# Routing of the dispatched feed-forward by sequence, with the slots zeroed two stages earlier

**Profiler page.** How to read it: one execution, slowest core, us unless ns; L and a number is a source line. 1 busy time by engine, 2 the same in 40 slices (tenths; PEclk the granted TensorE clock), 3 DMA queues, 4 the chain that set the end, 5 groups by cost and what they waited for, 6 DMA issues and landing times. The chain is left out here.

```text
span 1878.1 us, 25330 instructions
## 1 busy us (share of the span) xinstructions
PE 1521.0 (81%) x9201; PEld 930.5 (50%) x9222; DVE 1163.2 (62%) x2854; ACT 823.7 (44%) x1277; POOL 798.2 (42%) x835
## 2 busy tenths in 40 slices
PE   3677588899997999659998788979999999984094
PEld 2455455644444677424444567755554544533063
DVE  5656688568884775667885333257877778755002
ACT  4553244236664644425665343245545455430041
POOL 5441344512224855522223353335545556452633
PEclk8787699759997999857999889989999999996597
DMA  2000000100000000300000000000000000005123
GB/s 76 1 2 2 30 1 1 77 1 1 1 1 22 1 1 1 127 1 1 1 2 1 16 32 1 1 1 1 1 1 1 1 1 1 1 0 191 56 57 91
DMA packets 20827, 37.59 MB, mean 20 GB/s; under 512 B 1760, under 2 KB 18144, under 8 KB 19552
## 3 DMA queue, kind: packets, MB, share of 16 engines
q1 hardware_dynamic: 18656, 31.76, 4.9%
q0 software_dynamic: 2048, 4.21, 0.7%
HBM read 26.50 MB, written 9.47 MB: 19 GB/s over the span
## 5 line engine op out<-in xcount | busy, mean ns | idle before, releaser
L1859 DVE CUSTOM_DVE_ANT_0 s_masked_scores<-s_for_max,s_mask_qk 128x128 bf16<-128x128 f32 (+3 forms) x512 | 227.5, 487 | 63.4 <-PE s_for_max L1695 59.9
L2246 POOL TENSOR_TENSOR wbuf<-s_probs 128x1024 f32<-128x1024 f32 x64 | 152.1, 2377 | 206.9 <-ACT s_probs L2405 206.8
L1651 POOL TENSOR_SCALAR_AFFINE_SELECT s_probs<-s_probs 128x256 f32<-128x256 f32 x256 | 101.1, 408 | 312.3 <-ACT s_probs L1796 246.5
L2405 ACT ACTIVATE s_probs<-s_scores 128x1024 f32<-128x1024 f32 x128 | 132.3, 1034 | 201.8 <-PE s_scores L2327 201.8
L1140 POOL TENSOR_TENSOR s_hidden_lo<-s_hidden,s_hidden_hi 128x512 fp32r<-128x512 f32 x108 | 142.5, 1320 | 119.4 <-ACT s_hidden_hi L1251 119.2
L2447 DVE TENSOR_REDUCE s_negmax<-s_for_max 128x2 f32<-128x1024 f32 x126 | 152.1, 1207 | 21.2 <-PE s_for_max L2302 21.2
L1695 PE MATMUL s_for_max<-s_k_stack,s_q_stack 32*128 32x128 f32 (+3 forms) x512 | 137.9, 442 | 33.1 <-DVE s_max_wide L1859 26.8
L1695 PEld LDWEIGHTS s_for_max<-s_k_stack,s_q_stack 32*128 32x128 f32 x512 | 69.3, 205 | 169.5 <-DVE s_max_wide L1859 113.9
L2454 DVE RECIPROCAL s_recip<-s_pv_and_sums 128x128 f32<-128x128 f32 x128 | 116.7, 934 | 47.1 <-PE s_pv_and_sums L2353 47.1
L1796 ACT ACTIVATE s_probs<-s_scores 128x1024 f32<-128x1024 f32 x128 | 126.8, 1023 | 21.8 <-PE s_scores L1716 18.2
L2340 PE MATMUL s_pv_and_sums<-s_probs,s_v 128*64 128x512 f32 x512 | 123.9, 605 | 0.9 <-DVE wbuf L2462 0.9
(11 more groups left out here) (449 smaller groups left out, 3696.9 us busy)
## 6 DMA issues: line engine op xcount, KB each, us to landing
s_w<-extra SPq DMA_DIRECT2D x2, 2048.0 KB, 10.2
wbuf<-w SPq DMA_DIRECT2D x1, 3460.0 KB, 10.8
s_probs<-extra SPq DMA_DIRECT2D x1, 2898.0 KB, 9.6
wbuf<-w SPq DMA_DIRECT2D x1, 2888.0 KB, 14.6
wbuf<-w SPq DMA_DIRECT2D x1, 2124.0 KB, 8.4
dispatched<-s_empty_slots SPq DMA_DIRECT2D x1, 2064.0 KB, 16.6
s_rows<-dispatched SPq DMA_DIRECT2D x8, 258.0 KB
expert_rows<-s_empty_slots SPq DMA_DIRECT2D x1, 2048.0 KB, 22.1
```

The source lines that it names most:

```text
L1651: last = nc.gpsimd.affine_select(out=diag, in_=diag, compare_op=ALU.is_ge, fill=0.0, base=0, pattern=[[0, diag.shape[1]], [1, P]], channel ...
L1859: last = nc.vector.tensor_tensor_reduce(out=junk[:, m % 2, at:at + n], in0=p1[m % 2][:, at:at + n], in1=mask[:, S - n:S], scale=1.0, scala ...
L2246: nc.gpsimd.tensor_tensor(added[half], probs[:, g % 2, 2 * half, :, :], probs[:, g % 2, 2 * half + 1, :, :], ALU.add).then_inc(s_added, 1)
L2405: nc.scalar.activation(probs[:, g % 2, j, :, :], p2[:, :, :], ACT.Exp, scale=dh ** -0.5).then_inc(s_exp, 1)
```

**Timings so far.**

| | before |
|---|---|
| time, median of 3 | 1880.42 us (1876.57 to 1883.0) |
| time of the profiled execution | 1879.84 us |
| its span in the trace | 1878.1 us |
| granted TensorE clock, mean | 0.877 |
| PE / DVE / ACT / POOL busy | 1521.0 / 1163.2 / 823.7 / 798.2 us |
| first instruction of stage 7 | 1701.84 us |
| first and last scatter to the slots issued | 1739.54 and 1777.68 us |

**Reference program.**

```python
def _moe_forward(x, wg, w1, b1, w2, b2):          # E = 8, K = 2
    T = Bb * Ss                                   # 2048
    cap = int(K * CAP_FACTOR * ((T + E - 1) // E))   # 512 slots for each expert
    xt = x.reshape(T, Dd)
    scores = jax.nn.softmax(xt @ wg, axis=-1)
    gates_k, idx_k = jax.lax.top_k(scores, K)
    gates_k = gates_k / jnp.sum(gates_k, axis=-1, keepdims=True)
    masks = jax.nn.one_hot(idx_k, E, dtype=jnp.int32)
    m = jnp.transpose(masks, (1, 0, 2)).reshape(K * T, E)   # all first choices, then all second
    locs_full = jnp.cumsum(m, axis=0) - 1
    loc = jnp.sum(locs_full * m, axis=-1).reshape(K, T).T
    valid = (loc < cap).astype(xt.dtype)
    loc_c = jnp.clip(loc, 0, cap - 1)
    contrib = (xt[:, None, :] * valid[:, :, None]).reshape(T * K, Dd)
    disp = jnp.zeros((E, cap, Dd), xt.dtype)
    disp = disp.at[idx_k.reshape(-1), loc_c.reshape(-1)].add(contrib)
    h = jax.nn.relu(jnp.einsum('ecd,edh->ech', disp, w1) + b1[:, None, :])
    out = jnp.einsum('ech,ehd->ecd', h, w2) + b2[:, None, :]
    return jnp.einsum('tk,tkd->td', gates_k * valid, out[idx_k, loc_c])
```

**Modification.**

- In stage 5 GpSimd makes the empty rows, once it has done its work for the second sequence, and the two DMAs that clear the DRAM tensors are issued there. The tensors and the semaphore become shared.
- In stage 7 normalisation, router, choice and numbering go sequence by sequence (c = 0 to 3, 4 tiles each), and the indirect DMAs of the first choices of a sequence wait for that sequence alone. The 16 of the second choices come when all first choices are counted.
- The sums over tiles come out of further small products (`tri` and `ones`) with a running count beside them; the five doubling steps over `upto` go. The gates are worked out behind the indices.

```diff
 # stage 5, ternary_ffn
         def _(sp):
             sh.load_next(sp, stage)
+            if clear:
+                sp.wait_ge(s_empty, 3)
+                sp.dma_start(sh.disp[0:SLOTS7].rearrange("(p r) d -> p r d", p=P), empty[:, :, :]).then_inc(
+                    sh.slots_cleared, 16)
+                sp.dma_start(sh.outs[0:2 * T].rearrange("(p r) d -> p r d", p=P), empty[:, :, 0:D]).then_inc(
+                    sh.slots_cleared, 16)
+                sp.wait_ge(sh.slots_cleared, 32)
...
             for c in range(B):
+                if c == 2 and clear:
+                    nc.gpsimd.iota(empty_i[:, :], pattern=[[1, SLOTS7 // P]], base=T,
+                                   channel_multiplier=SLOTS7 // P).then_inc(s_empty, 1)
+                    nc.gpsimd.memset(empty[:, :, 0:D], 0.0).then_inc(s_empty, 1)
+                    pool.wait_ge(s_empty, 2)
+                    nc.gpsimd.tensor_copy(empty[:, :, D], empty_i[:, :]).then_inc(s_empty, 1)
                 if c + 1 < B:
                     ln.rstd_of(pool, c + 1)
...
 # stage 7, dispatched_ffn, GpSimd
+            ln.rstd_of(pool, 0)
             nc.gpsimd.memset(ones[:, :], 1.0).then_inc(s_const, 1)
...
+            pool.wait_ge(sh.slots_cleared, 32)
+            for c in range(B):
+                pool.wait_ge(s_idx, c + 1)
+                for t in range(c * TPC, (c + 1) * TPC):
+                    put(t)
+            pool.wait_ge(s_second, 1)
+            for t in range(NT):
+                put(NT + t)
...
 # TensorE
+            def count(c):
+                pe.wait_ge(s_chosen, c + 1)
...
+                ps, n = ps_count[c % 2], TPC * K16
+                flat = chosen[:, c * TPC:(c + 1) * TPC, :, :].rearrange("p t k e -> p (t k e)")
+                nc.tensor.matmul(ps[:, 0:n], tri[:, :], flat, start=True, stop=False, skip_group_check=True)
+                for i in range(1, TPC):
+                    nc.tensor.matmul(ps[:, i * K16:n], ones[:, :], flat[:, 0:n - i * K16], start=False,
+                                     stop=(i == TPC - 1), skip_group_check=True)
+                for i in range(TPC):
+                    last = nc.tensor.matmul(ps[:, n:n + K16], ones[:, :], flat[:, i * K16:(i + 1) * K16],
+                                            start=(i == 0), stop=(i == TPC - 1), skip_group_check=True)
+                last.then_inc(s_count, 1)
+
+            ln.turned(pe, 0)
+            route(0)
+            for c in range(1, B):
+                ln.turned(pe, c)
+                route(c)
+                count(c - 1)
+            count(B - 1)
...
 # VectorE: less_max(c) and choose(c) are the old steps on 4 tiles in place of 16
+            def keep(ts, k):
+                n = ts.stop - ts.start
+                us = slice(k * NT + ts.start, k * NT + ts.stop)
+                st.then(nc.vector.tensor_tensor(kept[:, ts, :], slot_of[:, ts, k, :], every(limit[:, :], n), ALU.is_lt))
+                st.then(nc.vector.tensor_tensor(kept[:, ts, :], kept[:, ts, :], chosen[:, ts, k, :], ALU.mult))
+                st.did(nc.vector.tensor_tensor(picked[:, ts, :], kept[:, ts, :], slot_of[:, ts, k, :], ALU.mult))
+                st.then(nc.vector.tensor_reduce(valid[:, us], kept[:, ts, :], AX.X, ALU.add))
+                st.did(nc.vector.tensor_reduce(where[:, us], picked[:, ts, :], AX.X, ALU.add))
+                st.then(nc.vector.scalar_tensor_tensor(out=gate[:, us], in0=valid[:, us], scalar=-1.0, in1=spare[:, us],
+                                                       op0=ALU.add, op1=ALU.mult))
+                st.then(nc.vector.tensor_tensor(where[:, us], where[:, us], gate[:, us], ALU.subtract))
+                return nc.vector.tensor_copy(idx[:, us], where[:, us])
+
+            def give_slots(c):
+                ts = slice(c * TPC, (c + 1) * TPC)
+                dve.wait_ge(s_count, c + 1)
+                within = ps_count[c % 2][:, 0:TPC * K16].rearrange("p (t k e) -> p t k e", t=TPC, k=top)
+                st.then(nc.vector.tensor_tensor(slot_of[:, ts, :, :], within, every(run[:, :, :], TPC), ALU.add))
+                st.did(nc.vector.tensor_tensor(run[:, :, :], run[:, :, :], ps_count[c % 2][:, TPC * K16:(TPC + 1) * K16].rearrange(
+                    "p (k e) -> p k e", k=top), ALU.add))
+                keep(ts, 0).then_inc(s_idx, 1)
+
+            ln.stats_of(dve, 0)
...
+            ln.scaled(dve, 0)
+            ln.stats_of(dve, 1)
...
+            ln.stats_of(dve, 2)
+            ln.stats_of(dve, 3)
+            less_max(0)
+            ln.scaled(dve, 1)
+            choose(0)
...
+            for c in range(B):
+                give_slots(c)
+                if c + 1 < B:
+                    less_max(c + 1)
+                if c + 2 < B:
+                    ln.scaled(dve, c + 2)
+                if c + 1 < B:
+                    choose(c + 1)
             st.wait()
+            st.then(nc.vector.tensor_tensor(slot_of[:, :, 1, :], slot_of[:, :, 1, :], every(run[:, 0, :], NT), ALU.add))
+            keep(slice(0, NT), 1).then_inc(s_second, 1)
...
-ROUTE_DISPATCH_STEPS = 36
+ROUTE_DISPATCH_STEPS = 96
```

More of the change, by code:

```diff
@@ L37, in cols @@
     return bass.ds(c * n, n)
+SLOTS7 = 2 * T
 class Steps:
@@ L78, in __init__ @@
         self.wsem = {s: ctx.enter_context(nc.semaphore(f"weights_loaded_{s}")) for s in weights}
+        if 7 in weights:
+            self.slots_cleared = ctx.enter_context(nc.semaphore("slots_cleared"))
+            self.disp = nc.dram_tensor("dispatched", [SLOTS7 + 2 * T, D + 1], F32, kind="Internal").ap()
+            self.outs = nc.dram_tensor("expert_rows", [2 * T + SLOTS7, D], F32, kind="Internal").ap()
     def sem(self, name):
@@ L1365, in ternary_ffn @@
         s_y, s_x = sem("y_summed"), sem("x_updated")
+        clear = 7 in sh.weights
+        if clear:
+            empty = sb("empty_slots", [P, SLOTS7 // P, D + 1])
+            empty_i = sb("empty_int", [P, SLOTS7 // P], mybir.dt.int32)
+        s_empty = sem("empty_slots_made")
         block = ctx.enter_context(nc.Block())
@@ L2484, in dispatched_ffn @@
     assert cap == S
-    GROUP = 4
+    GROUP, K16 = 4, top * n_exp
     with ExitStack() as ctx:
@@ L2492, in dispatched_ffn @@
         ps_y = [bank(f"y{i}") for i in range(2)]
-        ps_route, ps_count = bank("route"), bank("count")
+        ps_route, ps_count = [bank("route"), ps_up[0]], [bank("count"), ps_up[1]]
         ROW = D + 1
-        disp = nc.dram_tensor("dispatched", [slots + top * T, ROW], F32, kind="Internal").ap()
-        outs = nc.dram_tensor("expert_rows", [top * T + slots, D], F32, kind="Internal").ap()
+        disp, outs = sh.disp, sh.outs
+        assert slots == SLOTS7
         xn = sb("xn", [P, NT, ROW])
@@ L2499, in dispatched_ffn @@
         token_i = sb("token_int", [P, NT], mybir.dt.int32)
-        empty = sb("empty_slots", [P, slots // P, ROW])
-        empty_i = sb("empty_int", [P, slots // P], mybir.dt.int32)
         slot_i = sb("slot_int", [P, n_slot], mybir.dt.int32)
         slot = sb("slot", [P, n_slot])
+        slot_first = sb("first_slots", [P, n_exp])
         second = sb("second_choice", [P, n_exp, n_slot])
@@ L2514, in dispatched_ffn @@
         stat = sb("stat", [P, NT])
[L2515 to L2519, removed]
+        rank = sb("rank", [P, TPC, n_exp])
+        gt = sb("gt", [P, TPC, n_exp, n_exp])
+        eq = sb("eq", [P, TPC, n_exp, n_exp])
+        chosen = sb("chosen", [P, NT, top, n_exp], BF16)
+        slot_of = sb("slot_in_expert", [P, NT, top, n_exp])
+        run = sb("counts_so_far", [P, top, n_exp])
+        limit = sb("slot_limit", [P, n_exp])
+        kept, picked = sb("kept", [P, NT, n_exp]), sb("picked", [P, NT, n_exp])
+        weighted = sb("weighted", [P, NT, top, n_exp])
         gate = sb("gate", [P, U])
         total = sb("gate_sum", [P, NT])
-        upto = sb("counts_up_to", [P, 2, NT + U, n_exp])
-        loc = sb("loc", [P, U])
-        first = sb("first_slot", [P, U])
         valid = sb("valid", [P, U])
@@ L2535, in dispatched_ffn @@
         s_w1, s_w2 = sem("w1_loaded"), sem("w2_b2_loaded")
-        s_const, s_zero, s_zeroed = sem("constants_made"), sem("zeros_made"), sem("slots_cleared")
+        s_const = sem("constants_made")
         s_number, s_place, s_placed = sem("numbers_made"), sem("place_steps"), sem("places_ready")
@@ L2540, in dispatched_ffn @@
                                                       sem("choices_ready"), sem("counts_ready"))
-        s_route, s_idx = sem("route_steps"), sem("idx_ready")
+        s_route, s_idx, s_second = sem("route_steps"), sem("first_idx_ready"), sem("second_idx_ready")
         s_put, s_rows, s_turn, s_rowsT = sem("rows_put"), [sem(f"rows_loaded{i}") for i in range(3)], sem("rows_transposed"), sem("rowsT_ready")
@@ L2555, in _ @@
             sp.dma_start(b2[:, :], sh.extra[stage][:, 2 * n:]).then_inc(s_w2, 16)
[L2556 to L2559, removed]
             sp.wait_ge(s_put, 16 * U)
@@ L2575, in _ @@
         def _(pool):
+            ln.rstd_of(pool, 0)
```

(110 more changed lines are left out.)

**Effect.** The kernel now needs 1.1% less time.

The changed kernel takes 1858.51 us (median of 4, 1856.9 to 1861.49) beside 1881.71 us for the kernel before in the same session: ratio 0.9887, 95% interval 0.9868 to 0.9907, or 17.5 to 24.8 us. It is faster, and by more than forecast.

What follows compares the result with a forecast made beforehand. A serial chain through zeroing, router, numbering and 32 scatters was taken to set the end. Second indices near 1743, fourth sequence's scatters until 1745, plus 20 us gave 1765 against 1778.94, 13 to 14 us less: 1867 us, range 1861 to 1874.

Steps and rivals of the forecast that it cites:

- the 3.45 us of GpSimd's own zeroing: Last stage, GpSimd: zeroing the empty rows, 3.45 us, was to leave the serial chain ahead of the scatters.
- no scatter is saved: Last stage, GpSimd: all 32 scatters stay, at 1.23 us each; the change only starts them earlier.
- the zeroing costs nothing in the ternary stage: Ternary stage, GpSimd: the moved zeroing goes into an idle stretch of 14.41 us, so nothing was charged.
- VectorE's pace with four sequences, and then 20 scatters in a row: Last stage: VectorE feeds the scatters; the fourth sequence's hold GpSimd until about 1745, then 16 of second choices take 20 us.
- the experts behind are untouched: After the scatters: the experts and the way back were claimed to stay as they were.
- a gain of 13 to 14 us in this stage: Last stage: scatters ending at 1765 us, set against 1778.94, were to give 13 to 14 us less.
- the sum for the end of the scatters: Last stage: first choices end near 1740, fourth sequence's scatters about 1745, then 16 x 1.23 = 20 us, to 1765.
- The first index: Last stage, first sequence: quarter router, ranking steps of 0.45 us and some 20 small steps put it near 1718, 22 us earlier.
- a further sequence: Last stage, VectorE: each later sequence was estimated at 7.8 us, more than the 4.9 its four scatters take.
- the longer chain of VectorE steps costs twice the estimate: Last stage, feared: 96 dependent VectorE steps in place of 36 cost double; with slower scatters the kernel ends near 1884 us.
- scatters issued beside a busy VectorE slow down by half: Last stage, GpSimd, feared: scatters slow by half beside VectorE; with costlier VectorE steps the kernel ends near 1884 us.

**Why the prediction missed on the small side.**

**The cause of the gain, as the runs show it:** GpSimd issues 32 scatters in a row at about 1.27 us each, and before the change the first had to wait until all tokens were numbered. Now 12 of them run while VectorE still numbers later sequences. With that early sending alone taken back (all scatters wait for the last index) the kernel took 1879.51 us beside 1858.51, no faster than before (1881.21). The traces, from the begin of the stage to the start of its last scatter:

| | us | step |
|---|---|---|
| before | 77.10 | |
| zeros moved alone | 71.49 | -5.61 |
| zeros moved, routing by sequence, all scatters held for the last index | 75.70 | +4.21 |
| scatters sent as their indices become ready (the change) | 57.64 | -18.06 |

Routing by sequence, with 96 dependent steps for 36, is by itself slower; it pays because it lets the scatters begin. Of its 4.21 us, 3.6 lie ahead of the last index; 0.6 is a later start of the first scatter behind it (0.88 us after it, with the zeros moved alone 0.30), whose cause is open.

The steps do not simply add up. The early start needs the zeros elsewhere: with the zeroing alone put back into the last stage the changed kernel took 1869.6 us, half the gain lost, because the first scatter then waited for the second clearing DMA to land and began 28.7 us into the stage, though its index was ready at 17.1. The prediction counted only the 3.45 us of GpSimd's own zeroing as leaving the chain and did not speak of this wait; as the change moves the DMAs too, its sum does not suffer.

**Right in the prediction:** that no scatter is saved and the gain is an earlier start; that the zeroing costs nothing in the ternary stage (GpSimd idled 14.41 us there and still idles 10.53, and its next work comes no later); that VectorE's pace with four sequences, and then 20 scatters in a row, set the end; and that the experts behind are untouched.

**Wrong in size:** the forecast was 1867 us, in a range from 1861 to 1874, from a gain of 13 to 14 us in this stage. The stage gave 19.46, and the kernel took 1858.51. The mechanism held; the failing step is the sum for the end of the scatters, which came to 1765 us, 13.9 ahead of the 1778.94 it was set against. Three of its terms made the gain too small, one made it too large:
- The first index was put near 1718 us, 16.2 us after the stage's begin at 1701.84. It was ready 13.8 us after it (1714.23 - 1700.43). That is 2.4 us.
- For a further sequence 7.8 us were estimated, and the fourth index near 1740, 22 us after the first (3 x 7.8 less the scaling, which the last does not need). Measured were 6.68 us, and 1733.71 - 1714.23 = 19.5 us to the fourth: 2.5 us. By parts, estimated and measured: maximum 0.5 and 0.33, scaling 1.1 and 1.02, choice 3.3 and 3.09, wait for the counts 1.0 and 0.57, numbering 1.9 and 1.68. Every part was put too high, the wait for TensorE most.
- The end of the last scatter after the change (1765) was set against the start of the last scatter before it (1778.94): one scatter, 1.3 us, lost by the comparison of two different edges.
- The other way, a scatter was priced at 39.4 / 32 = 1.23 us, but between the starts of the first and the last lie 31 steps, so it is 1.27, and the 0.28 us from an index to its scatter were left out. From the fourth index on, 20 scatters come to 25.6 us where 25 had been allowed: 0.6 us.

So 13.9 + 2.4 + 2.5 + 1.3 - 0.6 = 19.5. The other 2.8 us of the span's 22.3 lie outside, 1.41 in the stages ahead and 1.43 behind. The five traces of this case begin the stage anywhere from 1700.43 to 1703.90 us, without order by where the zeroing is, and need 97.61 to 99.16 us behind the last scatter. So these 2.8 us are within what such stretches vary by and are not put down to the change; what makes them vary is open. Without them the kernel would have taken some 1861 us, an estimate (1858.51 + 2.8) at the very edge of the range.

**What the prediction feared did not come:** that the longer chain of VectorE steps costs twice the estimate, and that scatters issued beside a busy VectorE slow down by half. Every part came in below its estimate, as listed. In the 19.48 us from the first index to the fourth VectorE was busy 16.02 us, and 12 scatters took 12.09 us of GpSimd, 1.01 on average; the median of one is 0.958 us in both kernels. The Trainium skill, page "SBUF — State Buffer", section "SBUF: two separate sides", warns that while VectorE runs an operation in a 2-port mode, GpSimd cannot write the descriptors of its DMAs. That rule touches only steps in such a mode, and no run here shows outright which of these steps run in one. The likeliest is the scaling, as one of its four steps took 3.72 us beside GpSimd's memset in the kernel with the zeros put back, and 0.34 us in the changed kernel. Yet the scatter that started at 1721.18 us, beside the scaling of 1721.14 to 1722.25, took 0.96 us as any other. So no hold-up of that kind is seen in the scatters; 1.01 us against 0.96 is all that it could be.

**What to carry to other kernels.**

Where one engine issues a long row of equal transfers and another makes their indices in one piece, send each part as soon as its indices stand: what counts is how many transfers are left when the last index comes, even if making the indices by parts takes longer (here 4.2 us, against 18.1 won). Before starting transfers earlier, look for a condition that was hidden behind the old wait (here the clearing DMAs, landed at 1729.8 us and harmless while the first scatter came at 1739.54), and move it too. In the sum, set like edges against each other: start to start, or end to end; and divide the time between n starts by n - 1.

**What the runs showed of the hardware.**

- The scatter rows are issue, not transfer: GpSimd is shown busy for 0.96 us, the next begins 0.30 us after it, and the rows land 2.3 us after the start (medians of both kernels). The Trainium skill, page "Perfetto Trace Analysis", section "DMA Instruction — SWDGE (GPSIMD)", says that the profiler ends such an instruction when the descriptors are written and not when the data has moved; the trace agrees.
- A GpSimd memset can hold VectorE up. In the kernel with the zeros put back, the scaling of four tiles took 4.30 us beside a memset of 3.51 us, one of its steps alone 3.72; in the changed kernel, without the memset beside them, the four took 1.11 us.
- The router products, 32 of the same form, took 6.99 us in the kernel before, where the transposes ahead of them came in pieces with gaps, and 5.19 us with the zeros moved alone, where they came without one. The windows (stretch: us, busy us of PE, PEld, DVE, ACT and POOL, PEclk, DMA share, GB/s) show the granted clock, first of the kernel before, then of the one with the zeros moved alone:

```profile
1714.30:1722.60 8.30, 7.58 (x35) 7.12 (x34) 0.21 (x4) 0.59 (x1) 0.00 (x0) 0.50 0.98 359
```

```profile
1711.00:1712.00 1.00, 1.00 (x5) 0.66 (x4) 0.92 (x5) 0.59 (x1) 0.62 (x1) 0.50 1.07 459
1713.80:1715.00 1.20, 1.17 (x11) 1.17 (x11) 0.00 (x0) 0.00 (x0) 0.00 (x0) 1.00 1.02 437
1716.00:1717.00 1.00, 1.00 (x7) 1.00 (x6) 0.00 (x0) 0.00 (x0) 0.00 (x0) 0.50 1.15 492
```

  Before, TensorE ran at 0.50, its lower level of 1.2 GHz, throughout these products. With the zeros moved alone it rose during the gapless transposes to 1.00, 2.4 GHz, and fell back to 0.50 while the router products were still running, with TensorE busy without a break. The products that ran at the higher level are the 1.8 us, which nobody had counted on. In the changed kernel the router's quarters ran at 0.50 again (1.88 us each).
